# Attention stage: causal masks added in sixteen 32x32 tiles, the query product first in the step, query and key rotated apart, the normalisation on ScalarE

**Profiler page.** How to read it: one execution, slowest core, us unless ns; L and a number is a source line. 1 busy time by engine, 2 the same in 40 slices (tenths; PEclk the granted TensorE clock), 3 DMA queues, 4 the chain that set the end, 5 groups by cost and what they waited for, 6 DMA issues and landing times. The chain is left out here.

```text
span 798.8 us, 13129 instructions
## 1 busy us (share of the span) xinstructions
PE 724.4 (91%) x4237; PEld 390.5 (49%) x4237; DVE 540.4 (68%) x843; ACT 353.9 (44%) x509; POOL 193.7 (24%) x154
## 2 busy tenths in 40 slices
PE   8999999359999999999869875799999999999997
PEld 4444444246665766666544333344444444444443
DVE  2776779489888888888654777795437542755661
ACT  5665676124242242332433454565226651566320
POOL 2000000461131131121104766244203430244000
PEclk9999999599999999999979997799999999999999
DMA  8677972430000000000000111000010001000011
GB/s 250 210 237 222 271 231 94 153 106 2 1 1 0 0 0 0 0 0 0 1 27 27 53 53 53 1 0 0 14 40 0 0 0 40 14 0 0 1 53 53
DMA packets 25756, 44.07 MB, mean 55 GB/s; under 512 B 5216, under 2 KB 7040, under 8 KB 25728
## 3 DMA queue, kind: packets, MB, share of 16 engines
q1 hardware_dynamic: 24448, 39.52, 15.9%
q0 software_dynamic: 1280, 4.20, 1.8%
HBM read 31.12 MB, written 12.58 MB: 55 GB/s over the span
## 5 line engine op out<-in xcount | busy, mean ns | idle before, releaser
L439 PE MATMUL p_row<-h,act_t 128*128 128x512 f32 x256 | 114.6, 596 | 0.0
L1131 POOL TENSOR_TENSOR wqkv_raw<-wqkv_raw 128x512 f32<-128x512 f32 x56 | 82.4, 1472 | 84.2 <-ACT wqkv_raw L1191 83.3
L1417 PE MATMUL ps_gate<-x_hi,w_gu_t 128*128 128x512 f16 x256 | 99.1, 387 | 3.1 <-ACT wqkv_raw L1186 1.7
L1417 PE MATMUL ps_gate<-x_lo,w_gu_t 128*128 128x512 f16 x256 | 99.0, 387 | 0.0
L1417 PE MATMUL ps_up<-x_hi,w_gu_t 128*128 128x512 f16 x256 | 97.3, 380 | 0.0
L1417 PE MATMUL ps_up<-x_lo,w_gu_t 128*128 128x512 f16 x256 | 97.3, 380 | 0.0
L1279 DVE TENSOR_TENSOR hid<-ps_up,wqkv_raw 128x512 f32 (+1 forms) x64 | 44.2, 691 | 78.2 <-PE ps_up L1417 40.2
L439 PEld LDWEIGHTS p_row<-h,act_t 128*128 128x128 f32 x256 | 46.8, 190 | 51.0 <-issue 51.0
L595 POOL TENSOR_TENSOR r_cos<-qk,rope 128x640 f32<-128x640 f32 x16 | 26.4, 1651 | 171.6 <-DVE qk L723 171.6
L1191 ACT ACTIVATE wqkv_raw<-hid 128x512 f32 (+1 forms) x64 | 40.3, 630 | 60.0 <-DVE hid L1279 58.9
L1177 ACT CAST hn_hi<-hn_f 128x512 f32 (+1 forms) x64 | 39.3, 616 | 29.6 <-DVE hn_f L1244 25.7
(11 more groups left out here) (186 smaller groups left out, 1439.0 us busy)
## 6 DMA issues: line engine op xcount, KB each, us to landing
h<-in_L_ffn_w_gate_up_dram SPq DMA_DIRECT2D x16, 512.0 KB, 6.7
token_table<-h SPq DMA_DIRECT2D x32, 256.0 KB, 3.7
h<-in_L_tok_W_dram SPq DMA_DIRECT2D x7, 1024.0 KB, 8.3
qp_raw<-in_L_ffn_w_proj_dram SPq DMA_DIRECT2D x8, 512.0 KB, 3.7
out_dram<-wo_raw SPq DMA_DIRECT2D x16, 256.0 KB, 2.0
b_bc<-in_L_tok_b_dram SPq DMA_DIRECT2D x8, 256.0 KB, 5.9
h<-in_L_tok_W_dram SPq DMA_DIRECT2D x4, 256.0 KB, 3.9
wqkv_raw<-in_L_attn_Wq_dram SPq DMA_DIRECT2D x1, 1024.0 KB, 6.6
```

The lines of the kernel that those rows point to most:

```text
L439: last = nc.tensor.matmul(p_row[:, j % 2], act_t[:, c % 2, m, j * P:(j + 1) * P], w2[:, c % 2, m], start=(m == 0), stop=(m == KD - 1))
L1131: nc.gpsimd.tensor_tensor(acc, acc, sq[:, b], ALU.add).then_inc(acc_done, 1)
L1417: last = nc.tensor.matmul(bank[:, b], w_gu_t[:, k, bass.ds(col, P)], x[:, m % 2, k], start=(k == 0 and x is x2_hi), stop=(k == KD - 1 and ...
```

**Timings so far.**

- median of 3 runs: 800.57 us
- profiled execution, its own time: 800.59 us
- span of the trace: 798.8 us
- PE busy: 724.4 us (91%)
- DVE busy: 540.4 us (68%)
- ACT busy: 353.9 us (44%)
- POOL busy: 193.7 us (24%)

**Computes.**

```python
def attention(x, Wq, bq, Wk, bk, Wv, bv, Wo, bo):      # x: 16 x 128 x 512, layer-normalised
    q = (x @ Wq + bq).reshape(B, T, 16, 32)
    k = (x @ Wk + bk).reshape(B, T, 4, 32)              # 4 key/value heads, each used by 4 query heads
    v = (x @ Wv + bv).reshape(B, T, 4, 32)
    xq, xk = rope(q, cos, sin), rope(k, cos, sin)       # pairs of columns turned, rounded to bf16
    xk, xv = repeat(xk, 4), repeat(v, 4)
    qk = einsum('bhtd,bhsd->bhts', xq, xk)
    qk = where(tril, qk, -inf)
    attn = softmax(qk, -1) * 512 ** -0.5
    o = einsum('bhts,bhsd->bhtd', attn, xv)
    return o.reshape(B, T, 512) @ Wo + bo

h = token(x)
h = h + attention(layernorm(h))
h = h + feed_forward(layernorm(h))
```

**Change tried.**

- The two mask tiles are stored as four blocks of columns, and each mask goes into PSUM by sixteen products of a 32x32 piece of the identity with a 32 x 512 moving tile, instead of four of 128x128 with 128 x 512. GpSimd builds the tiles in the token phase, in eight selections of 32 partitions instead of two of 128.
- TensorE forms the query product right after the scores, then the values and the spread of the inverse denominators, then the key and value product. In the transposed scores the subtraction of the maxima comes after the transposes of the next input. The transposes of queries and keys come before the last quarter of the output product.
- VectorE rotates the queries and the keys apart; the cosine product of the keys goes from GpSimd to VectorE. The list of VectorE is put in another order.
- The normalisation goes from VectorE to ScalarE, as scale times input plus a shift that VectorE works out once for several sequences. ScalarE rounds the next input before the exponentials instead of behind them.
- The transposed maxima lie in the PSUM bank of the queries instead of that of the keys, and some waits are moved or dropped with it.

```diff
         early = w_proj_t[:].rearrange("p j d -> p (j d)")
-        mask_s = early[:, 0:REP * T].rearrange("p (r t) -> p r t", t=T)
-        mask_t = early[:, REP * T:2 * REP * T].rearrange("p (r t) -> p r t", t=T)
+        NQ = P // 32
+        mask_s = early[:, 0:NQ * T].rearrange("p (i t) -> p i t", t=T)
+        mask_t = early[:, NQ * T:2 * NQ * T].rearrange("p (i t) -> p i t", t=T)
...
@@ -270,10 +272,14 @@
             nc.gpsimd.memset(mask_s, 0.0)
             nc.gpsimd.memset(mask_t, 0.0).then_inc(ident_step, 1)
             pool.wait_ge(ident_step, 3)
-            nc.gpsimd.affine_select(out=mask_s, in_=mask_s, compare_op=ALU.is_ge, fill=MASKED, base=0,
-                                    pattern=[[0, REP], [-1, T]], channel_multiplier=1)
-            nc.gpsimd.affine_select(out=mask_t, in_=mask_t, compare_op=ALU.is_ge, fill=MASKED, base=0,
-                                    pattern=[[0, REP], [1, T]], channel_multiplier=-1)
+            for g in range(P // ROWG):
+                part = slice(ROWG * g, ROWG * (g + 1))
+                nc.gpsimd.affine_select(out=mask_s[part], in_=mask_s[part], compare_op=ALU.is_ge, fill=MASKED, base=0,
+                                        pattern=[[ROWG, P // ROWG], [-1, T]], channel_multiplier=1).then_inc(mask_step, 1)
+                pool.wait_ge(mask_step, 2 * g + 1)
+                nc.gpsimd.affine_select(out=mask_t[part], in_=mask_t[part], compare_op=ALU.is_ge, fill=MASKED, base=0,
...
-        max_bf = ps_x1[:, 256:512].bitcast(BF16).rearrange("p (r t) -> p r t", t=T)
+        max_bf = ps_x2[:, 0:256].bitcast(BF16).rearrange("p (r t) -> p r t", t=T)
...
 
             def add_output_bias(n):
                 pool.wait_ge(xn_done, n + 1)
+                pool.wait_ge(s_mm, n + 1)
                 nc.gpsimd.tensor_tensor(h[:, n], h[:, n], bo_bc[:], ALU.add).then_inc(bo_done, 1)
 
...
             def project_x(n):
                 act.wait_ge(xt_mm, n + 1)
-                wait(act, q_mm, n)
+                wait(act, kv_mm, n)
...
+            def norm(n):
+                act.wait_ge(xt_mm, n)
+                if isinstance(n, int) and n in (2, 4):
+                    act.wait_ge(shift_done, n // 2)
+                nc.scalar.activation(xn[:], h[:, n], ACT.Identity, bias=shift1[:, bass.ds(n, 1)],
+                                     scale=rstd1[:, bass.ds(n, 1)]).then_inc(xn_done, 1)
+
             def step(n, b):
                 if isinstance(n, int) and n == 1:
                     deviations(4, NB, 4)
+                if has_second(n):
+                    norm(n + 2)
                 if not is_first(n):
                     store_scale(n - 1)
                     for half in range(2):
                         round_output(n - 1, half)
                 store_nmt(n)
+                if has_second(n):
+                    project_x(n + 2)
                 for half in range(2):
                     exps(n, half)
-                if has_second(n):
-                    project_x(n + 2)
                 if not is_last(n):
                     store_qkt(n + 1)
...
+            def shift(n0, n1, done):
+                dve.wait_ge(rstd_done, done)
+                nc.vector.scalar_tensor_tensor(out=shift1[:, n0:n1], in0=mean1[:, n0:n1, 0], scalar=-1.0, in1=rstd1[:, n0:n1],
+                                               op0=ALU.mult, op1=ALU.mult).then_inc(shift_done, 1)
+
...
                 dve.wait_ge(kv_mm, n + 1)
-                wait(dve, cos_done, n)
                 wait(dve, pv_mm, n - 1)
-                nc.vector.tensor_tensor(qk[:, D:], ps_x1[:, 0:KV], bqkv[:, D:QK], ALU.add)
+                nc.vector.tensor_tensor(qk[:, D:], ps_x1[:, 0:KV], bqkv[:, D:QK], ALU.add).then_inc(k_out, 1)
                 nc.vector.tensor_tensor(v[:, b], ps_x1[:, KV:2 * KV], bqkv[:, QK:], ALU.add).then_inc(kv_out, 1)
...
+            def turn(c0, c1):
+
+                pair = lambda ap: ap[:, c0:c1].rearrange("p (n d two) -> p n d two", d=HD // 2, two=2)
+                for i in range(2):
+                    sin = rope[:, 1].rearrange("p (d two) -> p d two", two=2)[:, :, i].unsqueeze(1) \
+                        .to_broadcast([P, (c1 - c0) // HD, HD // 2])
+                    last = nc.vector.tensor_tensor(pair(r_sin)[:, :, :, i], pair(qk)[:, :, :, 1 - i], sin, ALU.mult)
+                return last
+
...
+            def rotate_query(n):
                 dve.wait_ge(sin_done, n + 1)
                 dve.wait_ge(cos_done, n + 1)
...
+            def turn_key(n):
+                dve.wait_ge(k_out, n + 1)
+                nc.vector.tensor_tensor(heads(r_cos[:, D:]), heads(qk[:, D:]), angle(0, D, QK), ALU.mult).then_inc(key_cos_done, 1)
+                turn(D, QK).then_inc(key_sin_done, 1)
+
+            def rotate_key(n):
+                dve.wait_ge(key_cos_done, n + 1)
+                dve.wait_ge(key_sin_done, n + 1)
                 nc.vector.tensor_tensor(rot[:, D:], r_cos[:, D:], r_sin[:, D:], ALU.add).then_inc(rot_done, 1)
...
             def step(n, b):
                 maxima(n)
-                if not is_first(n):
-                    invert(n - 1)
                 split_max(n)
...
                 if not is_last(n):
-                    store_kv(n + 1, 1 - b)
+                    store_q(n + 1)
+                if not is_first(n):
+                    invert(n - 1)
...
-                    dve.wait_ge(rstd_done, 4)
+                    shift(4, NB, 4)
+                if not is_last(n):
+                    rotate_sin(n + 1)
+                    rotate_query(n + 1)
+                if not is_first(n):
+                    for half in range(2):
+                        output(n - 1, half)
+                if not is_last(n):
+                    store_kv(n + 1, 1 - b)
+                if not is_first(n):
+                    for half in range(2):
+                        split_output(n - 1, half)
+                if not is_last(n):
+                    turn_key(n + 1)
+                    rotate_key(n + 1)
+                if is_first(n):
+                    statistics(8, 12)
                 if has_second(n):
-                    norm(n + 2)
+                    split_x(n + 2)
                 second = not isinstance(n, int) or n > 1
                 if second:
                     dve.wait_ge(h_done, n - 1)
                     nc.vector.bn_stats(h_stats[:, n - 2], h[:, n - 2]).then_inc(h_st, 1)
-                if not is_first(n):
-                    for half in range(2):
-                        output(n - 1, half)
-                if not is_last(n):
-                    store_q(n + 1)
-                if not is_first(n):
-                    for half in range(2):
-                        split_output(n - 1, half)
-                if not is_last(n):
-                    rotate_sin(n + 1)
-                    rotate(n + 1)
-                if is_first(n):
-                    statistics(8, 12)
-                if has_second(n):
-                    split_x(n + 2)
                 if not is_first(n):
                     residual(n - 1)
...
             def transpose_x(n):
                 pe.wait_ge(xn_done, n + 1)
                 wait(pe, kv_out, n)
-                wait(pe, nmt_out, n - 1)
...
-            def product(out, c0, c1, done, midway=None):
+            def product(out, c0, c1, done):
                 for k in range(KD):
-                    if k == KD // 2 and midway is not None:
-                        midway()
...
-            def project_q(n, midway=None):
+            def project_q(n):
+                pe.wait_ge(xlo_done, n + 1)
                 wait(pe, qkt_out, n)
-                product(ps_x2[:], 0, D, q_mm, midway)
+                product(ps_x2[:], 0, D, q_mm)
...
-            def mask(g, m):
-                nc.tensor.matmul(ps_s[:, g], identb[:], m, start=True, stop=False, skip_group_check=True)
+            def mask(m):
+
+                for i in range(P // HD):
+                    for g in range(NG):
+                        nc.tensor.matmul(ps_s[rows(i), g], identb[rows(g), rows(g)],
+                                         m[rows(g), i].unsqueeze(1).to_broadcast([HD, REP, T]),
+                                         start=True, stop=False, skip_group_check=True)
...
-                wait(pe, p_done, 2 * n)
-                for g in range(NG):
-                    mask(g, mask_s)
+                mask(mask_s)
...
-                    pe.wait_ge(kv_out, n + 2)
+                    pe.wait_ge(q_out, n + 2)
...
             def scores_t(n):
 
-                pe.wait_ge(max_done, n + 1)
-                for g in range(NG):
-                    mask(g, mask_t)
+                mask(mask_t)
                 for g in range(NG):
                     nc.tensor.matmul(ps_s[:, g], qk_t[rows(g), REP], qk_t[rows(g), 0:REP], start=False, stop=False,
                                      skip_group_check=True)
+
+            def subtract_max(n):
                 pe.wait_ge(nmt_out, n + 1)
                 for g in range(NG):
```

(67 more changed lines are left out.)

**Estimate beforehand.** Prediction: TensorE and VectorE, both nearly full in attention, bound the kernel by waiting for each other in turn; 1.3 us less per step over 15 steps gives 19 us, so 782 us, between 774 and 793.

**Effect.** Run time went down by 1.3%.

The changed kernel takes 791.1 us, the median of 4 runs, against 800.43 us; the ratio of the times is 0.9872, with a 95% interval of 0.9852 to 0.9893, which is 10.2 us less. The median counts one disturbed run, of 866.97 us, that the ratio leaves out; without it the median is 789.2 us. The profiled execution took 789.2 us with a span of 787.4 us (before: 800.59 and 798.8).

What follows compares the result with a forecast made beforehand.

Steps and rivals of the forecast that it cites:

- The two limits: Attention step of 14.8 us: TensorE busy 14.1 us, VectorE 12.8 us, both nearly full and waiting for each other in turn.
- gaps on VectorE: Idle 0.76 us at a step's turn for scores, 1.19 us mid-step for copied denominators; the new order covers both.
- The masks: Attention masks: sixteen overlapping tiles estimated at 0.5 us, against about 0.97 us from mask start to scores start.
- the way to the slower side: Masks in attention: tiles do not overlap, 3.5 us instead of 1.0, step 5 us longer, kernel some 860 us; slower 0.08.
- The step: Attention step falls to about 13.5 us, 1.3 us less than now.
- the chain that was followed: End of an attention step: split output, last output product, masks and scores on TensorE, giving about 13.5 us.
- TensorE's own list: TensorE's work in an attention step: 0.9 us less, leaving about 13.2 us.
- VectorE's work: Attention step: gives up normalisation, takes keys' cosine and two more small products, about even at 12.8 us.
- The sum: Whole attention: 1.3 us less per step over 15 steps is 19 us, all on the path; kernel 782 us.

**Why the prediction was right about the step and too high on the sum.**

**The main cause.** The kernel became 1.3% faster because a middle step of attention went from 14.69 to 13.53 us, and that needs both halves of the change: the smaller masks and the new order with its moves between engines. Each half put alone on the chip gained nothing for the kernel:

| step, us (TensorE busy + idle) | four full masks | sixteen tiles |
|---|---|---|
| old order | 14.69 (13.95 + 0.75) | 14.70 (13.10 + 1.60) |
| new order | 14.52 (14.30 + 0.22) | 13.53 (13.31 + 0.22) |
| kernel, old order | 800.4 us | 797.65 us, ratio 0.9994 (0.9969 to 1.0019) |
| kernel, new order | 804.26 us, ratio 1.0037 (1.001 to 1.0063) | 791.1 us, ratio 0.9872 (0.9852 to 0.9893) |

In the old order VectorE's list and the handovers at its ends set the step, so work taken from TensorE became idle time there, 0.85 us for 0.85 us. In the new order TensorE is idle for 0.22 us only, and what is taken from it counts in full: 0.99 us less work, 0.99 us off the step. Which of the moves in the new order makes TensorE the only limit was not taken apart, nor how much of that is owed to VectorE's list being 2.0 us shorter.

**The two limits.** The prediction said that TensorE and VectorE were both nearly full and waited for each other in turn, with gaps on VectorE of 0.76 us for the scores and 1.19 us for the copied denominators, and that the new order would cover both. It covers the first and more than half of the second: the wait before the maxima is gone and that for the denominators is 0.51 us. But the two engines do not go on waiting for each other in turn. VectorE now waits 1.87 us for the output product, and TensorE alone sets the step. What the old order costs shows in the kernel with the tiles alone, where both gaps stayed (0.70 and 1.18 us) and the step with them.

**The masks.** Sixteen small products were estimated at 0.5 us. From the start of a mask to the next product it is 0.37 us, against 0.97, and a step has two. The products do overlap in the array, so the way to the slower side, one tile after the other at 3.5 us a mask, did not come about. The Trainium skill's page "TensorEngine Tiling (Array Packing)", in "Key Properties", states that different tiles can load weights and multiply in parallel. The trace agrees: sixteen products with 512 columns in 0.43 us, where four products of the full array with 512 columns took 1.03 us.

**The step.** 13.5 us was forecast for a step and 13.53 measured, but not by the chain that was followed, from VectorE's split of the output through the last output product to the masks and scores on TensorE. In the changed kernel the split is done 0.55 us before TensorE takes up the output product:

```profile
306.52 0.75 DVE L812 TENSOR_TENSOR o_lo<-o_f,o_hi 128x256 fp32r<-128x256 f32 x2
...
307.82 0.50 PE L1000 MATMUL ps_den<-wo_hi,o_hi 128*128 128x512 f32 x1
```

What ends the step is TensorE's own list, put at 13.2 us and measured at 13.31. So the close hit is partly luck, in two places. VectorE's list was much shorter than forecast, and with 0.95 us of that given back TensorE did wait for the split and the step took 13.77 us. And of TensorE's work, put at 14.1 us less 0.9, the parts were 13.95 us, plus 0.35 that the new order adds (14.30 with the full masks), less 0.99 for the tiles; what the 0.35 us are was not traced.

**VectorE's work.** It was put at 12.8 us, unchanged, and that was wrong: it is 10.66 us. The splits of the output fell from 1094 to 414 ns each, and the sine products from 1029 ns with 320 columns to 498 ns with 256, those of the queries alone. In the kernel before they ran beside GpSimd (timeline of before):

```profile
309.65 2.10 DVE L776 TENSOR_TENSOR o_lo<-o_f,o_hi 128x256 fp32r<-128x256 f32 x2
309.82 1.66 POOL L595 TENSOR_TENSOR r_cos<-qk,rope 128x640 f32<-128x640 f32 x1 [11.48 <-DVE qk L723]
311.44 1.47 POOL L599 TENSOR_TENSOR h<-h,bo_bc 128x512 f32 x1
311.68 1.98 DVE L731 TENSOR_TENSOR r_sin<-qk,rope 128x320 f32<-128x320 f32 x2
```

In the changed kernel GpSimd's additions lie beside the maxima, which read PSUM, and its cosine product mostly beside the inverse, which reads PSUM too:

```profile
312.19 1.29 POOL L610 TENSOR_TENSOR h<-h,bo_bc 128x512 f32 x1 [8.60 <-ACT xn L663]
315.93 1.27 POOL L605 TENSOR_TENSOR r_cos<-qk,rope 128x512 f32<-128x512 f32 x1 [2.44 <-DVE qk L747]
```

When the addition was moved beside the splits, they took 916 ns instead of 414, and the step rose by only 0.24 us, for VectorE had room. So the duration of an operation in the rows of before contained the neighbour that it ran beside, and the prediction carried it over to a place without that neighbour. The Trainium skill's page "SBUF — State Buffer", in "SBUF: two separate sides", states that VectorE's operations with two SBUF inputs and GpSimd's that read SBUF share a pair of ports, which one holds for its whole operation while the other waits. The trace agrees: two splits that alone take 0.75 us took 1.76 beside a GpSimd addition of 1.27 us, not far from the 2.02 us of both one after the other.

**The sum.** This is the term that was mis-sized: 1.3 us times 15 steps was forecast as 19 us, and the change brought 10.2 us (11.4 in the two profiled spans). 13 middle steps brought 15.2 us, 1.17 us each, since the 14.8 us that the prediction took for a step was a mean over the two long first steps too. Those two became longer instead of shorter, 15.73 and 15.76 us before, 17.52 and 17.30 after, together 3.3 us. It is the order that lengthens them: with the tiles alone they took 15.75 and 15.85 us, with the new order and the full masks 18.75 and 19.90.

Both steps carry extra work of VectorE, the statistics of sequences that come later (2.8 us for four). In step 1 the old order had the inverse of the denominators ahead of them, the new order has it behind them. With the statistics of four sequences moved out of step 1, that step fell from 17.30 to 15.71 us, and TensorE's wait for the inverse from 1.4 to 0.2 us.

In step 0 the trace of the changed kernel shows another chain:

```profile
175.58 3.36 DVE L755 TENSOR_TENSOR r_sin<-qk,rope 128x256 f32<-128x256 f32 x2
175.82 1.28 POOL L610 TENSOR_TENSOR h<-h,bo_bc 128x512 f32<-128x512 f32 x1
177.04 1.27 POOL L605 TENSOR_TENSOR r_cos<-qk,rope 128x512 f32<-128x512 f32 x1
...
180.22 1.09 PE L909 MATMUL ps_x<-ident,xn 128*128 128x128 f32 x4 [3.44 <-DVE v L742]
...
183.24 1.94 ACT L647 ACTIVATE p<-ps_s 128x1024 f32<-128x1024 f32 x2
...
185.23 0.66 PE L938 MATMUL ps_s<-w_proj_t,identb 32*32 32x512 bf16 x16 [2.73 <-ACT p L647]
```

GpSimd gathers rows of the token table until 175.8 us, so its addition and its cosine product both fall beside VectorE's two sine products, which take 3.36 us there instead of 0.95. The evacuation of the keys and values comes behind these, and the transposes of the next input wait 3.44 us for it. Behind the transposes the new order has the subtraction of the maxima, so the exponentials begin 14.3 us after the row maxima (8.7 in the kernel before), and the next masks wait 2.73 us for them. TensorE's clock also falls there to the lower of its two levels, 0.50 from 180 to 185 us, after TensorE had done 0.27 us of work between 176.5 and 180 us; but with extra products of TensorE in step 0, which kept it at 1.00, step 0 became only 0.8 us shorter and step 1 no shorter. The chain of step 0 is read from the waits; no run took it apart.

The stretch before the first maxima, 1.5 us longer, is not explained by anything that the change does to attention; it is taken up in the last section.

**What to carry to other kernels.**

When two engines wait for each other in turn, price a saving on one of them with the other one's list as it will stand: the tiles took 0.85 us a step from TensorE and the old order turned all of it into waits. Multiply the gain of a middle step only by the steps that look like it, and follow the first and the last ones through the new order by themselves, above all where an engine does work for later there. A VectorE operation between SBUF operands that GpSimd runs beside is priced anew if the change moves either of them, by what it takes alone where GpSimd is no longer beside it.

**What the runs showed of the hardware.**

- GpSimd's selection on 32 partitions takes as long as on 128: 0.63 us for 32x512 and 0.64 for 128x512, so the eight selections of the new masks take four times as long as the two of before (5.0 against 1.3 us of work). They end at 13.4 us of the span and held nothing up that the trace shows: the copy behind them starts at 13.5 us, and TensorE wants it for the transposes at 31.2 us.
- At the start of the program the same eight products of TensorE took 1.14 us in the profiled execution of some kernels and 2.09 in that of others, with a granted clock of 1.00 in the records of both. In the kernel before and in the changed one:

```profile
7.48 1.14 PE L425 MATMUL p_hid<-emb_t,w_t 16*128 16x512 f32 x8 [0.77 <-ACT emb_t L285]
```

```profile
7.71 2.09 PE L431 MATMUL p_hid<-emb_t,w_t 16*128 16x512 f32 x8 [0.77 <-ACT emb_t L291]
```

  The token phase then ends some 2 us later. It was so in the profiled execution of three of the five kernels with the new selections (the changed one, the one with the statistics out of step 1, the one with the addition moved beside the splits) and in neither of the two with the old ones, but the kernel with the extra products and the one with the tiles alone have the new selections and took 1.14 us. So the selections alone do not decide it, and what does stays open. Whether it is part of the 6 us over which the runs of the changed kernel are spread (787.0 to 793.0) no run shows.
- Loading the exponential's table after a square root takes ScalarE 1.28 us, and in step 1 the output product waited 1.0 us for the exponentials behind it, in the changed kernel and in those with extra products in step 0 and with the statistics out of step 1.
